# Pair stage: one row pair of sixteen by ScalarE in full F32, and the last similarities made by VectorE from PSUM

## The chip, the cores and the metric

One Trainium2 chip, all 8 cores. The metric is the device time of the slowest core in microseconds (us), the median of several executions. Engines are called TensorE (PE in the profile), VectorE (DVE), ScalarE (ACT), GpSimd (POOL) and SyncE (SP).

## The reference

A block of four parts on `x` of shape (4, 512, 512): attention A with a learned sparse mask, a feed-forward, attention B, the feed-forward again. The change touches attention A alone, and of it the mask and the first scores:

```
h    = xn @ W1.T                                   # (B, S, 128)
pair = relu(h[:, :, None, :] - h[:, None, :, :] + b1)     # every row i with every key j
pair = relu(pair @ W2.T + b2)                      # 128 -> 64
sim  = pair @ W3.T + b3; sim[diagonal] = 0         # (B, S, S)
mask = 0 for the 51 largest sims of each row, -inf elsewhere
scores = q k / sqrt(2) + mask; attn = softmax(scores); out = attn v ...
```

Two cores share a batch element; in this stage each core makes all 512 rows against 512 keys.

## The kernel before, in words

The pair stage goes over four row tiles of 128 rows. A tile has 16 steps r, and a step two groups g; group n = 32 tile + 2 r + g holds four rows, as two row pairs (`which` 0 and 1). A tile thus has 64 row pairs, called units here. `order_of_pairs` writes the order of all steps by hand; each engine's program (`tensor`, `vector`, `scalar`, `gpsimd`, `sync`) takes from it what concerns it, in that order, and engines meet at semaphores.

For each row the first layer's input is a tile `pair_in` of 128 features x 512 keys. VectorE makes it as a minimum of packed words (two F16 halves in 32 bits, L810); TensorE then runs three F16 products for each row of the unit (L689: high half, low half and low weights), six matmuls a unit. The other way is one row pair in full F32: ScalarE makes both rows (`act_row`, L912), and TensorE runs one F32 product for each row (L682; an F32 matmul shows as two entries, so four a unit). Before, ScalarE has unit (g = 1, which = 1) of every odd r, one of eight. ScalarE also reads each finished unit out of PSUM (L902, `mid_made`), and TensorE takes `pair_mid` into the similarities in a PSUM bank (`layer2`, L704), for two steps r at a time, after the odd r. `pair_in` has 20 rooms, five groups; VectorE waits on `pair_out` for a room, TensorE on `pair_in_made` for a group.

When a tile's similarities are complete, which is in the middle of step r = 1 of the next tile, ScalarE copies them (L921), GpSimd zeroes the diagonal (L943), and VectorE finds the largest 56 in seven rounds (`top`, L828 and L829: MAX8, then MATCH_REPLACE8), one round after each odd r from r = 3, and writes the mask (L831) in an eighth. GpSimd makes six `early_keys` (L952) in tile 3 once the third tile's similarities are masked. After the last tile nothing is left of the pairs, so ScalarE's copy, GpSimd's diagonal, seven rounds and the mask come one after another, while TensorE runs 48 filler matmuls (L202). Then the scores of attention A begin, with VectorE reducing them to row maxima (L1197), two reductions a head. The first reduction, scores (0, 0), needs only the first two tiles' masks and stands ahead of the last rounds. VectorE also zeroes PSUM bank 6 with a memset (L1200) behind the second reduction.

## Time and profile before

| what | value |
|---|---|
| median of 3 executions | 733.44 us (732.8 to 778.08) |
| profiled execution, its own time | 732.48 us |
| its span, slowest core (core 2) | 731.2 us (cores: 727.3 to 731.2) |
| TensorE busy, share of the span | 700.0 us, 96% |
| VectorE, ScalarE, GpSimd busy | 467.3, 427.1, 163.3 us |
| granted TensorE clock of the core | 0.993 |

The span runs from the first to the last instruction of one profiled core. Busy time is a sum of durations, in which overlapping instructions of one engine are merged; a busy TensorE is not one at its peak.

### The profile page before, as it was taken

To read this page: it belongs to the slowest core of one execution; us is meant where nothing else is said; L and a number is where in the kernel's file an instruction comes from. 1 tells how busy PE (TensorE), PEld (TensorE's weight loads), DVE (VectorE), ACT (ScalarE), POOL (GpSimd) and SP (SyncE) were. 2 spreads that over 40 slices of the span, in tenths; PEclk is the share of its full clock that TensorE was granted. 3 is DMA by queue.
4 is the path that set the end of the run, shared out by engine and by line. 5 is a ranking of instruction groups with operands and counts; after the bars stand their busy time and mean duration, and the time that the engine had idled before them with its cause. 6 is when DMAs were issued, how large, how long until landed. Compare 5 with 4: busy or idle time off the path is not lost.

```text
span 731.2 us, 11195 instructions; the slowest of 8 cores (727.3 to 731.2 us)
## 1 busy us (share of the span) xinstructions
PE 700.0 (96%) x4379; PEld 396.7 (54%) x4392; DVE 467.3 (64%) x877; ACT 427.1 (58%) x689; POOL 163.3 (22%) x112
## 2 busy tenths in 40 slices
PE   6999999999999998899999899999998999998998
PEld 3353434334343343444453368888886554557997
DVE  4867869979997996876764275444345345546333
ACT  1678898888888881466676544333331234644542
POOL 2000000000006006986000015433220310006551
PEclk8999999999999999999999999999999999999999
DMA  4023000000000000000000065222331390039300
GB/s 105 1 51 124 1 2 1 1 1 2 1 1 1 1 3 0 1 1 1 2 1 2 0 225 219 104 87 87 100 117 43 74 185 2 2 100 330 131 2 29
DMA packets 11590, 39.16 MB, mean 54 GB/s; under 512 B 3361, under 2 KB 3889, under 8 KB 11026
## 3 DMA queue, kind: packets, MB, share of 16 engines
q1 hardware_dynamic: 10962, 37.89, 16.2%
q10 hardware_dynamic: 576, 0.56, 0.3%
q8 instruction: 35, 0.57, 0.3%
q14 instruction: 17, 0.14, 0.1%
HBM read 32.33 MB, written 0.52 MB: 45 GB/s over the span
## 4 chain that ended last, share of the span: by engine, by line
PE 87%; DVE 8%; ACT 2%; DMA 1%; issue 1%; POOL 0%; SPq 0%; DVEq 0%; ACTq 0%
PE ps L689 20%; PE ps L1458 18%; PE ps L1468 9%; PE ps L704 8%; PE ps L1165 4%; PE ps L1130 4%; PE ps L1108 4%; PE ps L682 4%; PE ps L1758 3%; PE ps L1814 2%; PE ps L1767 2%; PE ps L202 2%; DVE pair_in L810 1%; PE ps L1799 1%; PE ps L1777 1%
## 5 line engine op out<-in xcount | busy, mean ns | idle before, releaser
L810 DVE TENSOR_SCALAR pair_in<-key_words,row_words 128x512 f32<-128x512 f32 x448 | 184.8, 489 | 17.9 <-PE ps L689 17.1
L902 ACT ACTIVATE pair_mid<-ps,row_bias 128x512 f32<-128x512 f32 x224 | 147.8, 688 | 30.9 <-PE ps L689 26.4
L689 PE MATMUL ps<-pair_in,w_hi 128*64 128x512 f16 x896 | 145.2, 389 | 1.1 <-DVE pair_in L810 1.0
L1197 DVE TENSOR_REDUCE maxes<-ps 128x2 f32<-128x1024 f32 x64 | 75.0, 1220 | 34.2 <-PE ps L1108 34.2
L689 PEld LDWEIGHTS ps<-pair_in,w_hi 128*64 128x64 f16 x896 | 50.5, 108 | 75.3 <-DVE pair_in L810 16.1
L689 PE MATMUL ps<-pair_in,w_lo 128*64 128x512 f16 x448 | 87.9, 387 | 0.0
L1240 ACT ACTIVATE ex<-ps 128x512 f32<-128x512 f32 x112 | 61.2, 595 | 28.6 <-PE ps L1130 27.6
L1556 POOL TENSOR_TENSOR ffn_up_lo<-ffn_raw,ffn_up_hi 128x1024 fp32r<-128x1024 f32 x18 | 43.6, 2427 | 121.9 <-ACT ffn_up_hi L1530 121.9
L1509 DVE TENSOR_TENSOR ffn_down_lo<-ffn_raw,ffn_down_hi 128x512 fp32r<-128x512 f32 x32 | 47.4, 1482 | 26.7 <-ACT ffn_down_hi L1535 26.6
L704 PE MATMUL ps<-pair_mid,w_slide 128*32 128x512 f32 x512 | 61.6, 598 | 0.0
L1498 DVE TENSOR_TENSOR ffn_inner<-ffn_silu,ps 128x512 f32<-128x512 f32 (+1 forms) x32 | 17.7, 554 | 63.6 <-PE ps L1458 63.0
L1548 ACT ACTIVATE ffn_in_hi<-ffn_inner 128x512 fp32r<-128x512 f32 (+1 forms) x32 | 16.8, 525 | 71.1 <-DVE ffn_inner L1498 71.1
L943 POOL TENSOR_SCALAR_AFFINE_SELECT sim<-sim 128x512 f32<-128x512 f32 x3 | 1.8, 615 | 197.4 <-ACT sim L921 197.4
L202 PE MATMUL ps<-filler,ident_bf 128*128 128x512 bf16 x150 | 38.6, 402 | 7.1 <-POOL w_slide L599 2.6
L912 ACT ACTIVATE pair_in<-key_part,row_part 128x512 f32<-128x512 f32 x64 | 42.3, 711 | 0.0
L1468 PE MATMUL ps<-ffn_down_hi,ffn_in_hi 128*128 128x512 f32 x96 | 38.2, 398 | 2.6 <-DVE ffn_in_lo L1503 2.6
L1556 POOL TENSOR_TENSOR ffn_first_lo<-ffn_raw,ffn_first_hi 128x1024 fp32r<-128x1024 f32 x12 | 28.8, 2398 | 42.8 <-ACT ffn_first_hi L1530 42.8
L1468 PE MATMUL ps<-ffn_down_lo,ffn_in_hi 128*128 128x512 f32 x96 | 38.0, 396 | 0.0
L1468 PE MATMUL ps<-ffn_down_hi,ffn_in_lo 128*128 128x512 f32 x96 | 37.8, 394 | 0.0
L704 PEld LDWEIGHTS ps<-pair_mid,w_slide 128*32 128x32 f32 x512 | 13.4, 109 | 45.1 <-issue 45.1
L689 PEld LDWEIGHTS ps<-pair_in,w_lo 128*64 128x64 f16 x448 | 25.3, 108 | 21.1
L1542 ACT ACTIVATE ffn_silu<-ps 128x512 f32<-128x512 f32 (+1 forms) x32 | 15.5, 483 | 30.9 <-PE ps L1458 30.9
(247 smaller groups left out, 1172.3 us busy)
## 6 DMA issues: line engine op xcount, KB each, us to landing
ffn_raw<-in_w_ffn SPq DMA_DIRECT2D x32, 768.0 KB, 4.6
stack<-qk_halves SPq DMA_DIRECT2D x16, 192.0 KB, 4.2
wb_qk<-in_wb_qk SPq DMA_DIRECT2D x1, 2048.0 KB, 13.6
lam_in<-in_lambdas SPq DMA_DIRECT2D x1, 1024.0 KB, 6.5
wb_v<-in_wb_v SPq DMA_DIRECT2D x1, 1024.0 KB, 14.8
wb_proj<-in_wb_proj SPq DMA_DIRECT2D x1, 1024.0 KB, 17.0
stack<-qk_halves SPq DMA_DIRECT2D x8, 128.0 KB, 2.8
x<-in_x ACTq DMA_DIRECT2D x2, 256.0 KB, 6.3
```

The costliest lines, as they stand in the source:

```text
L202: k.nc.tensor.matmul(k.ps[:, bank, :], k.ident_bf[:, :], k.filler[:, :], start=True, stop=True)
L689: s = nc.tensor.matmul(ps[F2 * half:F2 * half + F2, bank + which, :], w_part[:, :], words.rearrange("p (s two) -> p s two", two=2)[:, :, o ...
L704: s = nc.tensor.matmul(ps[32 * c:32 * c + 32, SIM_BANKS[w], :], p.w3_slide[:, 30 - 2 * r:62 - 2 * r], p.pair_mid[:, n % NG, half, :], star ...
L810: s = nc.vector.tensor_scalar(p.pair_in[:, (4 * n + i) % N_PAIR, :], p.key_words[:, :], p.row_words[:, row:row + 1], None, ALU.min)
L902: nc.scalar.activation(p.pair_mid[:, n % NG, which, :], ps[:, bank + which, :], ACT.Relu, bias=bias).then_inc(p.mid_made, 1)
L912: s = nc.scalar.activation(p.pair_in[:, (4 * n + 2 + half) % N_PAIR, :], p.key_part[:, :], ACT.Relu, bias=p.row_part[:, row:row + 1], scal ...
L1197: nc.vector.tensor_reduce(maxes[:, 2 * pair:2 * pair + 2, n], ps[:, 2 * pair:2 * pair + 2, :], AX.X, ALU.max).then_inc(maxes_made, 1)
L1240: nc.scalar.activation(ex[:, i % N_EX, :], ps[:, EXP_BANKS[j], :], ACT.Exp, scale=2.0 ** -0.5).then_inc(ex_made, 1)
L1458: s = nc.tensor.matmul(ps[:, bank, 0:T], w_part[:, at_w:at_w + P], z_part[:, i, :], start=(m, i) == (0, 0), stop=(m, i) == (2, ND - 1))
L1468: s = nc.tensor.matmul(ps[:, OUT_BANK + t, :], i_part[:, u % 2, t * P:t * P + P], w_part[:, (u - first) % down_rooms, :], start=(u, m) == ...
L1509: nc.vector.tensor_tensor(down_lo[:, room, :], raw_of(f, u)[:, WU:WU + WD], down_hi[:, room, :].bitcast(F32), ALU.subtract).then_inc(f.dow ...
L1556: nc.gpsimd.tensor_tensor(up_lo(u), raw_of(f, u)[:, 0:WU], up_hi(u).bitcast(F32), ALU.subtract).then_inc(f.up_lo_made, 1)
```

## The change

ScalarE's full F32 unit is made for every fourth r (3, 7, 11, 15) only, so one unit of sixteen: four a tile for eight. The rows of r = 1, 5, 9, 13 go to VectorE and to three F16 products. The `act_row` ahead of tile 0 goes too. For the last tile, VectorE makes the similarities in one instruction from PSUM: (sum + b3 x scale) x off_diagonal; b3_scaled is one more tiny instruction in tile 0, and off_diagonal is set by GpSimd in tile 3, ahead of the early keys. The result is larger than before by a common factor, which doesn't change the order of the values. VectorE's program now has the last `sim` ahead of the mask of tile 2, which still stands in the list of rounds. The scores (0, 0) follow the last mask instead of standing ahead of the rounds, and one zero matmul of TensorE clears bank 6 in place of VectorE's memset.

```diff
@@ -314,13 +314,12 @@
             order.append((after[part],))
         if part in idle:
             order.append(("busy", SIM_BANKS[1], idle[part]))
-    order.append(("act_row", 0, 1))
     rounds, behind = [], []
     for tile in range(NT):
         for r in range(16):
             order.append(("pair", tile, r))
-            if r % 2 and (tile, r) != (NT - 1, 15):
-                order.append(("act_row", tile + (r + 2) // 16, (r + 2) % 16))
+            if r % 4 == 1:
+                order.append(("act_row", tile, r + 2))
             if r % 2:
                 for step in behind:
                     order.append(("layer2", *step))
@@ -332,6 +331,8 @@
             if r % 2 and rounds and (r > 1 or rounds[0][1] < tile - 1):
                 order.append(rounds.pop(0))
             order += [("project", part) for part in FIRST_LATER.get(r, ()) if tile == 0]
+            if (tile, r) == (NT - 1, 2):
+                order.append(("early_sim",))
             if tile == NT - 1 and 2 <= r < 2 + EARLY_KEYS:
                 order.append(("early_keys", r - 2))
     order += [("layer2", *step) for step in behind] + [("sim", NT - 1)]
@@ -344,7 +345,7 @@
     order = [("own_keys", c) for c in range(EARLY_KEYS, 10)] + [("values",)]
     order += [("own_keys", c) for c in range(10, len(COPIES))]
     maxima = [("scores", n, pair) for n in range(HA) for pair in range(2)]
-    order += [maxima.pop(0), ("busy", 5, 48)] + [("top", NT - 1, i) for i in range(8)]
+    order += [("busy", 5, 48), ("zero_out",)] + [("top", NT - 1, i) for i in range(8)] + [maxima.pop(0)]
     for t in range(NT):
         order += [maxima.pop(0), ("turn", t), ("busy", 5, 2)]
     order.append(("first_split",))
@@ -418,6 +419,8 @@
     a.wout_t = sb(mem, "wout_t", [KA + 1, D])
     a.last_sim = sb(mem, "last_sim", [P, S + PAD])
     a.last_best = sb(mem, "last_best", [P, 8])
+    a.off_diagonal = sb(mem, "off_diagonal", [P, S])
+    a.b3_scaled = sb(mem, "b3_scaled", [P, 1])
     a.small = signal("small_a")
     a.small_all = 16 * 4
     a.mask_made = signal("mask_made")
@@ -676,8 +679,8 @@
                 pe.wait_ge(p.pair_in_made, n + 1)
                 for which in range(2):
                     pe.wait_ge(p.mid_made, 2 * (n - 2) + which + 1)
-                    if r % 2 and g and which:
-                        pe.wait_ge(p.act_row_made, 8 * tile + r // 2 + 1)
+                    if r % 4 == 3 and g and which:
+                        pe.wait_ge(p.act_row_made, 4 * tile + r // 4 + 1)
                         for half in range(2):
                             s = nc.tensor.matmul(ps[F2 * half:F2 * half + F2, bank + which, :], p.w2_scaled[:, :],
                                                  p.pair_in[:, (4 * n + 2 + half) % N_PAIR, :], start=True, stop=True)
@@ -784,6 +787,7 @@
                 dve.wait_ge(p.row_upper_made, 2)
                 dve.wait_ge(p.scale_made, 2)
                 chain(nc.vector.reciprocal(p.out_scale[:, 1:2], p.out_scale[:, 0:1]))
+                chain(nc.vector.tensor_tensor(a.b3_scaled[:, :], p.b3_all[:, :], p.out_scale[:, 0:1], ALU.mult))
                 nc.vector.tensor_tensor(halves(p.row_words[:, P:S])[:, :, 0], p.row_part[:, P:S],
                                         halves(p.row_words[:, P:S])[:, :, 1], ALU.subtract).then_inc(p.words_made, 1)
             elif part == "qk_low":
@@ -804,13 +808,19 @@
             dve.wait_ge(p.words_made, 2 if tile == 0 else 3)
             for g in range(2):
                 n = 32 * tile + 2 * r + g
-                for i in range(2 if r % 2 and g else 4):
+                for i in range(2 if r % 4 == 3 and g else 4):
                     dve.wait_ge(p.pair_out, 2 * (n - N_PAIR // 4) + i // 2 + 1)
                     row = tile * P + 32 * (2 * g + i // 2) + 2 * r + i % 2
                     s = nc.vector.tensor_scalar(p.pair_in[:, (4 * n + i) % N_PAIR, :],
                                                 p.key_words[:, :], p.row_words[:, row:row + 1], None,
                                                 ALU.min)
                 s.then_inc(p.pair_in_made, 1)
+        elif (kind, *at) == ("sim", NT - 1):
+
+            dve.wait_ge(p.sim_made, NT)
+            dve.wait_ge(p.mid_read, 32 * NT)
+            nc.vector.scalar_tensor_tensor(a.last_sim[:, 0:S], ps[:, SIM_BANKS[(NT - 1) % 2], :], a.b3_scaled[:, 0:1],
+                                           a.off_diagonal[:, :], ALU.add, ALU.mult).then_inc(p.sim_copied, 1)
         elif kind == "top":
             tile, i = at
             sim, best = sim_of(tile), best_of(tile)
@@ -825,6 +835,8 @@
 
             if i < 7:
                 dve.wait_ge(p.sim_made, tile + 1)
+                if tile == NT - 1:
+                    dve.wait_ge(p.sim_copied, NT)
                 chain(nc.vector.max(best, sim))
                 chain(nc.vector.match_replace(sim, best, sim, TAKEN))
             else:
@@ -897,7 +909,7 @@
                     act.wait_ge(p.pair_out, 2 * n + which + 1)
                     rows = (tile * P + 32 * (2 * g + which) + 2 * r) // 2
                     bias = p.row_bias[:, rows:rows + 1]
-                    if r % 2 and g and which:
+                    if r % 4 == 3 and g and which:
                         bias = p.out_scale[:, 2:3]
                     nc.scalar.activation(p.pair_mid[:, n % NG, which, :], ps[:, bank + which, :], ACT.Relu,
                                          bias=bias).then_inc(p.mid_made, 1)
@@ -912,7 +924,7 @@
                 s = nc.scalar.activation(p.pair_in[:, (4 * n + 2 + half) % N_PAIR, :], p.key_part[:, :],
                                          ACT.Relu, bias=p.row_part[:, row:row + 1], scale=-1.0)
             s.then_inc(p.act_row_made, 1)
-        elif kind == "sim":
+        elif kind == "sim" and at[0] < NT - 1:
             tile, = at
             w = tile % 2
             act.wait_ge(p.words_made, 3)
@@ -932,7 +944,16 @@
             pool.wait_ge(p.scale_made, 1)
             nc.gpsimd.tensor_scalar(p.out_scale[:, 2:3], p.out_scale[:, 0:1], p.b2_twice[:, :], None,
                                     ALU.mult).then_inc(p.scale_made, 1)
-        elif kind == "sim":
+        elif (kind, *at) == ("early_sim",):
+
+            pool.wait_ge(p.sim_made, NT - 1)
+            nc.gpsimd.memset(a.last_sim[:, S:S + PAD], SENTINEL)
+            nc.gpsimd.memset(a.off_diagonal[:, :], 1.0).then_inc(k.pool_setup, 1)
+            pool.wait_ge(k.pool_setup, STACKS_EDGED + 1)
+            nc.gpsimd.affine_select(out=a.off_diagonal[:, :], in_=a.off_diagonal[:, :], compare_op=ALU.not_equal,
+                                    fill=0.0, base=(NT - 1) * P, pattern=[[-1, S]],
+                                    channel_multiplier=1).then_inc(p.sim_made, 1)
+        elif kind == "sim" and at[0] < NT - 1:
 
             tile, = at
             sim = sim_of(tile)
@@ -947,7 +968,7 @@
             c, = at
             pool.wait_ge(p.stacked, 16 * 12)
             pool.wait_ge(a.own_step_made, 1)
-            pool.wait_ge(p.sim_made, NT - 1)
+            pool.wait_ge(p.sim_made, NT)
             pool.wait_ge(a.own_keys_made, c)
             nc.gpsimd.tensor_scalar(a.early_keys[:, c, :], a.ks[:, COPIES[c][0] // CHUNK, :], key_factor(a, c), None,
                                     ALU.mult).then_inc(a.own_keys_made, 1)
@@ -999,7 +1020,6 @@
         signal(n) for n in ("edges_made", "mask_t_made", "maxes_made", "maxes_turned", "max_t_made", "ao_t_made"))
     sums_turned, ao_made, ao_turned, feat_made, out_done = (
         signal(n) for n in ("sums_turned", "ao_made", "ao_turned", "feat_made", "out_done"))
-    bank_zero = signal("bank_zero")
     in_place = [signal("maxima_even"), signal("maxima_odd")]
 
 
@@ -1086,6 +1106,9 @@
         step = (kind, *at)
         if kind == "busy":
             keep_busy(k, *at)
+        elif kind == "zero_out":
+
+            keep_busy(k, OUT_BANK, 1)
         elif kind == "turn":
             t, = at
             side_free(step)
@@ -1154,7 +1177,6 @@
             group, keys, j = at
             c, in_chunk = divmod(group, GROUPS)
             pe.wait_ge(v_aug_made, 4)
-            pe.wait_ge(bank_zero, 1)
             pe.wait_ge(ao_t_made, c)
             if 4 * group >= LAST_TURN:
                 pe.wait_ge(ex_made, nth_pair(4 * group + 3, keys) + 1)
@@ -1196,8 +1218,6 @@
             dve.wait_ge(scores_done, nth_scores(n, pair) + 1)
             nc.vector.tensor_reduce(maxes[:, 2 * pair:2 * pair + 2, n], ps[:, 2 * pair:2 * pair + 2, :], AX.X,
                                     ALU.max).then_inc(maxes_made, 1)
-            if at == (0, 1):
-                nc.vector.memset(ps[:, OUT_BANK, :], 0.0).then_inc(bank_zero, 1)
         elif kind == "divide":
             t, = at
             sums = ps[:, side_bank[step], 0:2 * P].rearrange("p (u c r) -> p u c r", u=2, r=32)
```

## Rows read from the trace of the kernel before

**Rows 1.** The page, part 4: the chain that ended last, share of the span by engine.
```profile
PE 87%; DVE 8%; ACT 2%; DMA 1%; issue 1%; POOL 0%; SPq 0%; DVEq 0%; ACTq 0%
```
**Rows 2.** Two windows of 30 us in the pair stage: busy of each engine, clock.
```profile
120.00:150.00 30.00, 30.00 (x250) 11.76 (x248) 29.72 (x73) 25.82 (x40) 0.00 (x0) 1.00 0.01 2
210.00:240.00 30.00, 29.69 (x244) 11.24 (x240) 24.87 (x53) 26.30 (x41) 11.35 (x8) 1.00 0.01 1
```
**Rows 3.** Timeline, TensorE, one period of four `pair` half steps: start, length, what.
```profile
125.21 0.42 PE L689 MATMUL ps<-pair_in,w_hi 128*64 128x512 f16 x2
...
129.96 1.03 PE L682 MATMUL ps<-pair_in,w_scaled 128*64 128x512 f32 x4
...
130.92 1.92 PE L704 MATMUL ps<-pair_mid,w_slide 128*32 128x512 f32 x16
...
132.78 0.41 PE L689 MATMUL ps<-pair_in,w_hi 128*64 128x512 f16 x2
```
**Rows 4.** Timeline, VectorE, the same stretch of tile 1.
```profile
119.74 5.64 DVE L810 TENSOR_SCALAR pair_in<-key_words,row_words 128x512 f32<-128x512 f32 x14
...
125.29 0.70 DVE L828 MAX8 best<-sim 128x8 f32<-128x517 f32 x1
...
126.82 5.64 DVE L810 TENSOR_SCALAR pair_in<-key_words,row_words 128x512 f32<-128x512 f32 x14
```
**Rows 5.** Timeline, three engines, the beginning of tile 3 (idle and its releaser in brackets).
```profile
223.64 0.41 PE L689 MATMUL ps<-pair_in,w_hi 128*64 128x512 f16 x2
...
225.19 0.70 DVE L828 MAX8 best<-sim 128x8 f32<-128x517 f32 x1 [4.16 <-POOL sim L943]
...
225.35 9.45 POOL L952 TENSOR_SCALAR early_keys<-ks,own_step 112x512 fp32r<-112x512 f32 x5 [0.20 <-POOL sim L943]
...
226.72 9.19 DVE L810 TENSOR_SCALAR pair_in<-key_words,row_words 128x512 f32<-128x512 f32 x14
...
234.39 0.41 PE L689 MATMUL ps<-pair_in,w_hi 128*64 128x512 f16 x2 [0.29 <-DVE pair_in L810]
...
234.90 1.61 POOL L952 TENSOR_SCALAR early_keys<-ks,own_head 112x512 fp32r<-112x512 f32 x1
...
237.35 5.64 DVE L810 TENSOR_SCALAR pair_in<-key_words,row_words 128x512 f32<-128x512 f32 x14
...
239.47 0.42 PE L689 MATMUL ps<-pair_in,w_hi 128*64 128x512 f16 x2
```
**Rows 6.** Timeline, the beginning of tile 0.
```profile
25.65 12.76 DVE L810 TENSOR_SCALAR pair_in<-key_words,row_words 128x512 f32<-128x512 f32 x32
...
32.60 1.02 PE L682 MATMUL ps<-pair_in,w_scaled 128*64 128x512 f32 x4
```
**Rows 7.** Timeline, from the last layer-two product to the running score maxima.
```profile
275.54 2.78 PE L704 MATMUL ps<-pair_mid,w_slide 128*32 128x512 f32 x24
...
278.42 0.78 ACT L921 ACTIVATE last_sim<-ps,b_all,out_scale 128x512 f32<-128x512 f32 x1 [2.07 <-PE ps L704]
...
280.50 1.23 DVE L1197 TENSOR_REDUCE maxes<-ps 128x2 f32<-128x1024 f32 x1 [7.35 <-PE ps L1108]
281.64 0.69 DVE L828 MAX8 last_best<-last_sim 128x8 f32<-128x517 f32 x1
...
292.34 0.59 DVE L831 TENSOR_SCALAR mask<-last_sim 128x512 bf16<-128x512 f32 x1
...
294.10 1.23 DVE L1197 TENSOR_REDUCE maxes<-ps 128x2 f32<-128x1024 f32 x1 [1.17 <-PE ps L1108]
...
295.82 9.07 DVE L1197 TENSOR_REDUCE maxes<-ps 128x2 f32<-128x1024 f32 x8
```
**Rows 8.** Three source lines: duration ns least/median/most, first and last start.
```profile
L792 DVE SCALAR_TENSOR_TENSOR qk_lo<-ps,b_qk,qk_hi x1: 743/743/743, 43.1 to 43.1; 128x512 fp32r<-128x512 f32 x1
...
L1262 POOL MEMSET v_aug<- x1: 1377/1377/1377, 286.4 to 286.4; 128x1536 f32 x1
...
L943 POOL TENSOR_SCALAR_AFFINE_SELECT last_sim<-last_sim x1: 614/614/614, 279.3 to 279.3; 128x512 f32<-128x512 f32 x1
```

## Prediction

> **What bounds the kernel now.** I read the page's chain first: 87% of the span is TensorE's and 8% VectorE's [rows 1]. So a change on another engine counts only where that engine holds TensorE up. The next view is the table of windows over the pair stage. In tile 1 TensorE is busy all of 30.00 us, but VectorE has 29.72 us of busy time too, and ScalarE 25.82 [rows 2]. By that number VectorE has nothing left to give. Busy time misleads here, as a row's duration (0.48) is longer than the distance to the next one, so the timeline decides. TensorE's period of four groups per `layer2` pair (steps r even and odd) runs from 125.21 to 132.78, 7.57 us [rows 3]. Its seven F16 units take 129.96 - 125.21 = 4.75, or 0.68 each; the F32 unit takes 130.92 - 129.96 = 0.96; the similarities take 132.78 - 130.92 = 1.86. VectorE's period is 126.82 - 119.74 = 7.08: fourteen rows in 5.64 (0.403 each) and a round, 126.82 - 125.29 = 1.53, less 0.09 of overlap [rows 4]. So VectorE has 0.49 us of slack in each period.
>
> The exception is tile 3. GpSimd's early keys run from 225.35 to 236.51, and the fourteen rows beside them take 9.19 us, 0.65 each, where they took 5.64 alone [rows 4, 5]. There TensorE waits 0.29 us for VectorE, and a period takes 239.47 - 231.20 = 8.27, where 231.20 is 223.64 plus a normal 7.57 minus a hundredth [rows 5]. In that window TensorE's busy time is down to 29.69 [rows 2]. At the end of the stage the chain is VectorE's: from the end of the last similarities at 278.32 to 292.34 + 0.59 only a copy, a diagonal, a reduction and the rounds are on the way [rows 7].
>
> **Conversions on TensorE.** Sixteen units of 32 turn from F32 to F16, and each saves 0.96 - 0.68 = 0.28 us where TensorE is the bound [rows 3]. The period with r = 1, 5, 9 or 13 becomes 7.29, the other stays 7.57; the pair lasts 14.86. Of the four in tile 0, the first brings nothing: the stage begins on VectorE, whose rows start at 25.65 and come every 0.403 [rows 6]. Group 3 had two of them, ready after 14 rows at 31.3, and TensorE took it at 32.60 - 0.68 = 31.92. Now it needs 16 rows, 25.65 + 6.45 + about 0.15 = 32.25. That is 0.33 later, and the unit is 0.28 shorter. Three in tile 0, four each in tiles 1 and 2 are left: 11 x 0.28 = 3.1 us saved, if VectorE keeps up.
>
> **Does it keep up in tiles 1 and 2?** Every second period has sixteen rows: 7.08 + 2 x 0.403 = 7.89 for 7.29 of TensorE's. The two together are 14.97 against 14.86. VectorE loses 0.11 in two periods where it gained 0.98. What it lives on is its lead after the round for which it waits at the beginning of a tile. By tile 3's rows it starts the next rows 226.72 - 223.64 = 3.08 after TensorE's period began, so the first group is ready at 3.08 + 1.61 + 0.1 = 4.8; TensorE wants it at 7.57, a lead of 2.8 [rows 5]. Tiles 1 and 2 have no early keys beside this. Within a period of 16 rows VectorE makes a group in 1.61 and TensorE eats it in 1.36, so the lead shrinks by 0.6 to 0.8, and the next period of 14 gives most of it back: 2.8, 2.2, 2.7, 2.1, 2.6, 2.0 at the starts of the periods, 1.2 at the thinnest. It is never zero. At the next tile's r = 1 the short mask stands in place of a round, which gives about 1 us back. VectorE then reaches the wait for the similarities about 0.5 to 1 us before they are there, where it stood 4.16 idle before [rows 5]. So no stall, and the cover is used up almost whole. If a row came every 0.42 instead of 0.403, TensorE would stall.
>
> **Tile 3.** GpSimd gets the ones (a memset of 512 columns, by L1262's 1536 in 1.377 about 0.46), 0.1 for the pad and the diagonal in 0.61 [rows 8] ahead of the early keys: about 1.3 us with its waits. They lie beside VectorE's MAX8 and MATCH_REPLACE8, which took 1.53 with early keys beside them and 1.53 without [rows 4, 5], so I price them at nothing for VectorE. But they push the early keys from 225.35 to about 226.65, end 237.8. They are wanted only after the last mask, so that itself costs nothing. VectorE's next rows are now sixteen, all beside early keys: 226.72 + 16 x 0.65 = 237.1. On the clock of the old trace, group 106 starts at 234.39 as before, group 107 (four rows now) at 237.2, F16 units and similarities follow, and the period ends at 237.2 + 1.36 + 1.86 = 240.4, where it ended at 239.47 [rows 5]. VectorE's round ends at 238.67, group 108 is ready at 240.4, with no lead. From here on every group costs TensorE 1.61 and not 1.36 until the `layer2` products let VectorE catch up: groups at 240.45, 242.05, 243.65, 245.0; end 248.5, where before it was 247.04. The next period (7.29 if free) ends at 255.8 (before 254.61), then 263.7 (262.18), 271.0 (269.8), and the last similarities start at 277.0, against 275.54 [rows 7]. So tile 3 comes out 1.45 us slower, where its conversions alone would make it 1.1 faster. Bounds: with no contention at all, -1.1 - 0.7 (the old stall too); with rows at the contended 0.65 for four more, +1.45 + 1.0. I take +1.45.
>
> The Trainium skill (SBUF — State Buffer, section SBUF: two separate sides) speaks harder against this change: the pair of ports that GpSimd and a two-port VectorE instruction share "is an exclusive lock, not a bandwidth split", and the loser waits for the other's whole instruction. The rows disagree in size: fourteen rows got through beside six early keys [rows 5]. One row per early key is what the rule would leave.
>
> **The end of the stage.** From the last similarities' end to the first MAX8 it was 281.64 - 278.32 = 3.32: ScalarE's copy, GpSimd's diagonal, then the reduction of scores (0, 0) [rows 7]. Now: a hop of 0.10, VectorE's instruction from PSUM, by the same kind at L792 0.74 [rows 8], and tile 2's mask, which was free before and now stands behind it, at most 0.59 as the last one [rows 7]: 1.4, so 1.9 saved. All engines wait for that mask; it is there 1.4 after the end, and before they had been let go at 1.2 to 1.5, so GpSimd's keys and the fillers start as before. The rounds stay 292.34 - 281.64 = 10.70, and 1.76 from the mask to the first reduction behind it [rows 7]. Then come two reductions at 9.07 / 8 = 1.13 where one and the memset took 295.82 - 294.10 = 1.72 [rows 7]. Head 1's reduction starts at 1.4 + 10.70 + 1.76 + 2.27 = 16.1 after the similarities' end, where it was 17.5: 1.4 saved. The zero matmul lies in the fillers' time, and TensorE's scores for the next pair lie beside the first reduction. Eight reductions follow back to back [rows 7], so this gain isn't given back at once. If tile 2's mask and the reduction cost more than I say, the gain is 0.7; if the mask overlaps, 1.8.
>
> b3_scaled (one column) lies in tile 0 where VectorE has no rounds, so nothing. No DMA is moved. ScalarE loses sixteen of its 32 pairs of rows, but it isn't the bound, with 25.82 busy of 30.00 [rows 2].
>
> **Sum.** -3.1 + 1.45 - 1.4 = -3.05 against the profiled execution's 732.48, so 729.4. The median stands 0.96 above that execution: 730.4.
>
> **Rivals.** (1) VectorE's cover holds even in tile 3, as the early keys' contention is weaker on the new order or it resumes sooner: -3.1 - 1.1 - 1.4 = -5.6, 727.8. For it: the only stall before was 0.29. Against it: two more contended rows cost 1.3 by themselves. Chance 0.15. (2) The end piece gives nothing, because something else opens the scores (keys, the placing of the maxima): -1.65, 731.8. Chance 0.14. (3) On the other side: VectorE becomes the bound of tiles 1 to 3 throughout. Two periods with rows at a distance d cost it 30 d + 2.88 against 14.86. At 0.43, 15.8, it is 0.9 behind in each, eats its lead of 1.2 at the thinnest point within each tile, and stalls about 1 us each in tiles 1 and 2 and 2.4 more in tile 3: +4.4 on the sum, so 734.8, slower than before. It comes out slower from about 0.42. For it: 29.72 busy of 30.00. Against: 5.64 for fourteen rows in period after period. Chance 0.13. (4) The F32 units weren't TensorE's own time but hid ScalarE's, and the saving isn't seen: -1.4 and a smaller loss in tile 3, about 732.5. Against: ScalarE has 25.82 busy of 30.00 with the F32 rows still on it [rows 2]. Chance 0.06. (5) A whole-instruction lock in tile 3, six rows by 237.8 and ten more at 0.403: 241.8 instead of 237.1, so +4.7, 735.1. Chance 0.02; this is the skill's rule above.
>
> **How the numbers follow.** My forecast has 0.50, 730.4 with a spread of its own from 729 to 732. The range takes in the first, second and fourth rival and the bounds of tile 3 and the end: 727.5 to 734.0, with 0.15 outside. A measurement of this kernel tells about 2% (14.7 us) from no change, and no case reaches that: faster 0.01, same 0.97, slower 0.02.
>
> **What would show it.** Sixteen F32 units in place of 32 and a pair of periods at 14.86 in tiles 1 and 2. VectorE's wait for the similarities down from 4.16 to about 1 or less in tiles 2 and 3. TensorE idle for VectorE by more than 1 us in tile 3 around the seventh and eighth group and little in tiles 1 and 2. MAX8 1.4 after the last similarities, and head 1's reduction 16.1 after them. I am wrong if rows come closer or further apart than 0.403 in the longer runs, if the contended rows aren't 0.65, or if the gain at the end is gone by the first exponentials.

## The result, and the profile after

The changed kernel takes 729.24 us (median of 10) against 733.02 for the kernel before in the same series. The ratio is 0.9953, with a 95% interval from 0.9943 to 0.9964, which is 2.6 to 4.2 us faster. That is too small to be called faster by the 2% bound, but a ratio of 1 lies well outside the interval. The profiled execution took 728.92 us, with a span of 727.7 on its slowest core (core 3), where it was 732.48 and 731.2.

The span can't be split by comparing one core before with one after. VectorE's first rows of the pair stage start anywhere from 20.9 to 25.7 us, from core to core. So I measured stretches inside each core. "Pairs" runs from VectorE's first `pair_in` row to the start of the last similarities matmul, "maxima" from there to the start of the last running maximum (the reduction).

| kernel | pairs, all 8 cores | maxima, the 8 cores | ratio to before |
|---|---|---|---|
| before | 252.1 | 115.1 to 115.2 in 3, 116.2 to 116.3 in 5 | |
| changed | 251.0 to 251.1 | 113.1 to 113.2 in 8 | 0.9953 (0.9943 to 0.9964) |
| pairs only | 250.7 | 115.1 to 115.2 in 2, 116.1 to 116.2 in 6 | 0.9982 (0.9972 to 0.9991) |
| end only | 252.4 | 113.1 to 113.2 in 8 | 0.9970 (0.9952 to 0.9988) |
| diagonal late | 250.6 to 250.7 | 113.1 to 113.2 in 8 | 0.9933 (0.9920 to 0.9947) |
| keys in tile 0 | 248.6 | 113.1 to 113.2 in 8 | 0.9912 (0.9899 to 0.9926) |
| no F32 rows | 256.2 to 256.3 | 113.1 to 113.2 in 8 | 1.0028 (1.0013 to 1.0043) |
| scores first | 251.0 to 251.1 | 115.0 to 115.1 in 7, 116.7 in 1 | 0.9989 (0.9980 to 0.9999) |
| F32 unit in the middle | 251.1 to 251.2 | 113.2 in 8 | 0.9948 (0.9934 to 0.9961) |
| best | 247.9 | 112.9 to 113.1 in 8 | 0.9910 (0.9896 to 0.9923) |

The ratios leave out executions in a slower state of the chip (the cores of one die or of both at a lower granted clock), and the first run with 58 fillers and the one with 38, further down, have none, as most of theirs were in it, in the stages behind the maxima, with four and six cores of their profiles. Their pair stage is within 0.1 us of the other runs' all the same.

So in every core the pair stage gave 1.0 us and the stretch to the maxima 2.0, or 3.1 where the core had been one of the five at 116.2 to 116.3. For the other three that is 3.0 in all. The ratio gives 3.4, and the 0.4 between is not placed; the starts and the stretches behind the maxima differ by more than that from core to core.

The page's chain after, to set beside [rows 1]:

```profile
PE 89%; DVE 6%; ACT 3%; DMA 1%; issue 1%; POOL 0%; DVEq 0%; ACTq 0%; SPq 0%
```

TensorE is still the bound. The two windows that answer to [rows 2]:

```profile
120.00:150.00 30.00, 30.00 (x256) 12.09 (x252) 29.72 (x73) 23.55 (x37) 0.00 (x0) 1.00 0.01 2
210.00:240.00 30.00, 28.14 (x240) 10.86 (x234) 28.70 (x61) 22.02 (x35) 12.70 (x10) 1.00 0.00 1
```

In tile 1 TensorE stays at 30.00 and VectorE at 29.72. This window can't show VectorE's new load: in both kernels VectorE works through it without a pause, 61 rows and four rounds. Over a whole tile it makes 120 rows where it made 112, and what is left of its wait at the beginning of the next tile shows that. In the window with the beginning of tile 3 TensorE has lost 1.86 us where it lost 0.31.

A pair of TensorE's periods in the timeline after, for [rows 3]:

```profile
106.64 0.42 PE L692 MATMUL ps<-pair_in,w_hi 128*64 128x512 f16 x2
...
112.20 1.92 PE L707 MATMUL ps<-pair_mid,w_slide 128*32 128x512 f32 x16
114.05 0.42 PE L692 MATMUL ps<-pair_in,w_hi 128*64 128x512 f16 x2
...
118.83 1.02 PE L685 MATMUL ps<-pair_in,w_scaled 128*64 128x512 f32 x4
119.78 1.92 PE L707 MATMUL ps<-pair_mid,w_slide 128*32 128x512 f32 x16
121.64 0.42 PE L692 MATMUL ps<-pair_in,w_hi 128*64 128x512 f16 x2
```

The all-F16 period lasts 114.05 - 106.64 = 7.41 and not 7.29; the other, with its F32 unit, is 121.64 - 114.05 = 7.59. A conversion is worth 0.18, not 0.28.

VectorE's waits for the similarities in tiles 2 and 3 and the beginning of tile 3, for [rows 5]:

```profile
160.49 0.70 DVE L840 MAX8 best<-sim 128x8 f32<-128x517 f32 x1 [1.20 <-POOL sim L964]
...
220.32 0.70 DVE L840 MAX8 best<-sim 128x8 f32<-128x517 f32 x1 [1.16 <-POOL sim L964]
...
221.85 10.72 DVE L814 TENSOR_SCALAR pair_in<-key_words,row_words 128x512 f32<-128x512 f32 x16
...
234.01 5.64 DVE L814 TENSOR_SCALAR pair_in<-key_words,row_words 128x512 f32<-128x512 f32 x14
```
The same stretch on GpSimd:
```profile
220.38 0.52 POOL L951 MEMSET off_diagonal<- 128x512 f32 x1
220.97 0.62 POOL L953 TENSOR_SCALAR_AFFINE_SELECT off_diagonal<-off_diagonal 128x512 f32<-128x512 f32 x1
221.78 9.68 POOL L973 TENSOR_SCALAR early_keys<-ks,own_step 112x512 fp32r<-112x512 f32 x5 [0.20 <-POOL off_diagonal L953]
231.56 1.61 POOL L973 TENSOR_SCALAR early_keys<-ks,own_head 112x512 fp32r<-112x512 f32 x1
```
And on TensorE:
```profile
218.77 0.42 PE L692 MATMUL ps<-pair_in,w_hi 128*64 128x512 f16 x2
...
226.33 0.42 PE L692 MATMUL ps<-pair_in,w_hi 128*64 128x512 f16 x2
...
229.83 0.41 PE L692 MATMUL ps<-pair_in,w_hi 128*64 128x512 f16 x2 [0.59 <-DVE pair_in L814]
...
232.62 0.41 PE L692 MATMUL ps<-pair_in,w_hi 128*64 128x512 f16 x2 [1.23 <-DVE pair_in L814]
...
235.95 0.42 PE L692 MATMUL ps<-pair_in,w_hi 128*64 128x512 f16 x2
...
243.77 0.42 PE L692 MATMUL ps<-pair_in,w_hi 128*64 128x512 f16 x2
```

The wait for the similarities, which is VectorE's spare time, has gone from 4.16 to 1.2, and TensorE waits 0.59 + 1.23 = 1.82 for rows that lie beside the early keys. The starts of the periods tell more than the two waits. From 226.33, the start of the period with both waits, to 235.95 it is 9.62 us, where such a period takes 7.41 elsewhere, and the next one takes 243.77 - 235.95 = 7.82 for 7.59 though no wait is listed in it. So 2.4 us are lost, and from there on the periods are as in tile 1.

The end of the stage after, VectorE, for [rows 7]:

```profile
274.83 0.75 DVE L822 SCALAR_TENSOR_TENSOR last_sim<-ps,b_scaled,off_diagonal 128x512 f32<-128x512 f32 x1 [3.90 <-PE ps L707]
275.50 0.42 DVE L843 TENSOR_SCALAR mask<-sim 128x512 bf16<-128x512 f32 x1
276.00 0.70 DVE L840 MAX8 last_best<-last_sim 128x8 f32<-128x517 f32 x1
...
286.71 0.82 DVE L843 TENSOR_SCALAR mask<-last_sim 128x512 bf16<-128x512 f32 x1
287.80 12.54 DVE L1219 TENSOR_REDUCE maxes<-ps 128x2 f32<-128x1024 f32 x11 [0.27 <-PE ps L1131]
```
And TensorE:
```profile
271.86 2.78 PE L707 MATMUL ps<-pair_mid,w_slide 128*32 128x512 f32 x24
276.12 10.74 PE L202 MATMUL ps<-filler,ident_bf 128*128 128x512 bf16 x49 [1.48 <-DVE last_sim L822]
286.69 0.59 PE L1129 MATMUL ps<-mask,ident_bf 128*128 128x512 bf16 x2
286.94 0.82 PE L1131 MATMUL ps<-early_keys,qs 96*128 96x512 f32 x2
```

From the similarities' end (271.86 + 2.78 = 274.64) to the first MAX8 it is 1.36 us, where it was 3.3. Eleven reductions in 12.54 are 1.14 each, so head 1's first reduction starts at 287.80 + 2.28 = 290.08, 15.4 after the end, where it was 17.5.

### The profile page after: what moved, and what is told of

The parts are those of the page before. It is cut to its first block, busy times and chain, and to the rows that moved or that the text cites. A ratio compares the mean times of both kernels' runs of the same rounds, so it can differ in the third digit from the quotient of the medians.

```text
span 727.7 us, 11257 instructions; the slowest of 8 cores (723.0 to 727.7 us)
## 1 busy us (share of the span) xinstructions
PE 698.1 (96%) x4425; PEld 395.6 (54%) x4425; DVE 480.8 (66%) x910; ACT 405.4 (56%) x656; POOL 163.9 (23%) x113
## 4 chain that ended last, share of the span: by engine, by line
PE 89%; DVE 6%; ACT 3%; DMA 1%; issue 1%; POOL 0%; DVEq 0%; ACTq 0%; SPq 0%
PE ps L692 21%; PE ps L1478 18%; PE ps L1488 9%; PE ps L707 8%; PE ps L1187 4%; PE ps L1153 4%; PE ps L1131 4%; PE ps L202 4%; PE ps L1778 3%; PE ps L1834 2%; PE ps L1787 2%; PE ps L685 2%; DVE pair_in L814 2%; PE ps L1819 1%; PE ps L1797 1%
## 5 line engine op out<-in xcount | busy, mean ns | idle before, releaser
L814 DVE TENSOR_SCALAR pair_in<-key_words,row_words 128x512 f32<-128x512 f32 x480 | 197.6, 489 | 12.1 <-PE ps L692 11.2
L914 ACT ACTIVATE pair_mid<-ps,row_bias 128x512 f32<-128x512 f32 x240 | 157.3, 688 | 52.6 <-PE ps L692 48.1
L692 PE MATMUL ps<-pair_in,w_hi 128*64 128x512 f16 x960 | 155.3, 389 | 2.6 <-DVE pair_in L814 2.5
L692 PEld LDWEIGHTS ps<-pair_in,w_hi 128*64 128x64 f16 x960 | 54.0, 108 | 81.7 <-DVE pair_in L814 20.0
L692 PE MATMUL ps<-pair_in,w_lo 128*64 128x512 f16 x480 | 94.0, 387 | 0.0
L1219 DVE TENSOR_REDUCE maxes<-ps 128x2 f32<-128x1024 f32 x64 | 74.9, 1221 | 26.0 <-PE ps L1131 26.0
L202 PE MATMUL ps<-filler,ident_bf 128*128 128x512 bf16 x157 | 41.4, 410 | 7.9 <-POOL w_slide L602 2.6
L692 PEld LDWEIGHTS ps<-pair_in,w_lo 128*64 128x64 f16 x480 | 27.0, 108 | 22.5
L1187 PE MATMUL ps<-ex,v_aug 128*12 128x512 f32 x232 | 34.2, 601 | 0.0
## 6 DMA issues: line engine op xcount, KB each, us to landing
wb_qk<-in_wb_qk SPq DMA_DIRECT2D x1, 2048.0 KB, 14.3
wb_proj<-in_wb_proj SPq DMA_DIRECT2D x1, 1024.0 KB, 17.5
```

What stands on the lines that cost most here:

```text
L202: k.nc.tensor.matmul(k.ps[:, bank, :], k.ident_bf[:, :], k.filler[:, :], start=True, stop=True)
L692: s = nc.tensor.matmul(ps[F2 * half:F2 * half + F2, bank + which, :], w_part[:, :], words.rearrange("p (s two) -> p s two", two=2)[:, :, o ...
L814: s = nc.vector.tensor_scalar(p.pair_in[:, (4 * n + i) % N_PAIR, :], p.key_words[:, :], p.row_words[:, row:row + 1], None, ALU.min)
L914: nc.scalar.activation(p.pair_mid[:, n % NG, which, :], ps[:, bank + which, :], ACT.Relu, bias=bias).then_inc(p.mid_made, 1)
L1187: s = nc.tensor.matmul(ps[32 * column:32 * column + 3 * GROUPS, OUT_BANK, :], v_aug[:, 2 * keys + j, n, :], values_of(n, keys, j), start=( ...
L1219: nc.vector.tensor_reduce(maxes[:, 2 * pair:2 * pair + 2, n], ps[:, 2 * pair:2 * pair + 2, :], AX.X, ALU.max).then_inc(maxes_made, 1)
```

## The experiments

The kernels ran beside the kernel before on the same chip. Where an expectation gives a time for the pair stage, it counts to the end of the last matmul, 0.6 us more than the table.

**Which part gives what.** The pairs alone are the edits of the diff with `act_row` or `r % 4` in them, on the kernel before; the end alone is the changed kernel with this:

```diff
+    order.append(("act_row", 0, 1))
-            if r % 4 == 1:
-                order.append(("act_row", tile, r + 2))
+            if r % 2 and (tile, r) != (NT - 1, 15):
+                order.append(("act_row", tile + (r + 2) // 16, (r + 2) % 16))
...
-                    if r % 4 == 3 and g and which:
+                    if r % 2 and g and which:
```

> The kernel before with the row pairs of the change alone (one F32 unit of sixteen); the last similarities and the order after them as before. Theory: from VectorE's first row to the last similarities' end the pair stage goes from 252.7 us to about 251.7, as in the changed kernel: tiles 0 to 2 gain 11 conversions at 0.20 us each (2.2) and tile 3 gives 1.2 back. From there on everything lies as before, so some 1.0 of the 3.4 us of the whole change. Rival: the ones and the diagonal of GpSimd in tile 3, which this kernel lacks, are what costs tile 3; then its pair stage comes out at 250.5 or less.

> The changed kernel with the F32 units back at one of eight; only the end piece is changed. Theory: the pair stage takes 252.7 us as before, give or take 0.1; head 1's first reduction comes 15.4 us after the last similarities' end, where it was 17.5; so about 2.0 us faster than the kernel before. Rival: the gain at the end needs TensorE's clock or keys of the changed kernel and shows as 1.4 or less.

Pairs alone: 1.4 us less pair stage and a ratio of 0.9982. End alone: 2.0 less in the maxima, but 0.3 more in the pair stage, ratio 0.9970. The two parts nearly add up: -1.4 + 0.3 = -1.1 for the pair stage, -1.0 measured together. The 0.3 to 0.4 was foreseen by no theory in full, and the end alone was to leave the pair stage within 0.1. By the expectation's count pairs alone is at 251.3, between the theory's 251.7 and the rival's 250.5. The timeline of pairs alone in tile 3 shows the cause, against the three fences of the changed kernel above:

```profile
223.22 0.70 DVE L827 MAX8 best<-sim 128x8 f32<-128x517 f32 x1 [1.19 <-POOL sim L942]
223.38 9.45 POOL L951 TENSOR_SCALAR early_keys<-ks,own_step 112x512 fp32r<-112x512 f32 x5 [0.20 <-POOL sim L942]
224.75 10.32 DVE L809 TENSOR_SCALAR pair_in<-key_words,row_words 128x512 f32<-128x512 f32 x16
...
232.42 0.42 PE L688 MATMUL ps<-pair_in,w_hi 128*64 128x512 f16 x2 [0.27 <-DVE pair_in L809]
...
235.13 0.42 PE L688 MATMUL ps<-pair_in,w_hi 128*64 128x512 f16 x2 [1.16 <-DVE pair_in L809]
```

Here the early keys start 0.16 us behind MAX8, and 1.4 us of them lies beside the round, which isn't slowed. In the changed kernel GpSimd's ones and diagonal take that place, and the keys lie beside rows alone: sixteen rows take 10.72 for 10.32, and TensorE waits 1.82 for 1.43.

**The ones and the diagonal.** The edits: `early_sim` at step 10 of tile 3 instead of 2, and the keys' wait on it taken back to the third tile's.

```diff
-            if (tile, r) == (NT - 1, 2):
+            if (tile, r) == (NT - 1, 10):
                 order.append(("early_sim",))
...
-            pool.wait_ge(p.sim_made, NT)
+            pool.wait_ge(p.sim_made, NT - 1)
```

> The changed kernel with GpSimd's ones and diagonal for the last tile set in step 10 of tile 3, behind the six early keys, and the keys starting as early as in the kernel before. Theory: what these two instructions cost is that the keys start 1.2 us later and so lie wholly beside VectorE's sixteen rows instead of partly beside its MAX8 and MATCH_REPLACE8; the sixteen rows go from 10.72 back to 10.32 us and the pair stage from 251.7 to 251.3 (0.4 less), as in the kernel with the pairs alone. Rival: their cost is nothing or lies elsewhere; then 251.7 stays.

Measured: pairs 250.7 for 251.1, the 0.4 expected, and the sixteen rows again take

```profile
221.88 10.31 DVE L814 TENSOR_SCALAR pair_in<-key_words,row_words 128x512 f32<-128x512 f32 x16
```

So instructions of GpSimd that slow nobody themselves cost 0.4 us by pushing others to a worse place.

**The early keys.** GpSimd makes them in steps 10 to 15 of tile 0; the `own_step` products move there, to step 9.

```diff
-            if tile == NT - 1 and 2 <= r < 2 + EARLY_KEYS:
-                order.append(("early_keys", r - 2))
+            if tile == 0 and 10 <= r < 10 + EARLY_KEYS:
+                order.append(("early_keys", r - 10))
...
-            pool.wait_ge(p.sim_made, NT)
```

> The changed kernel with GpSimd's six early keys made in tile 0 (steps 10 to 15) instead of tile 3, where VectorE has no rounds; the tiny products that they need are made in step 9 of tile 0. Theory, that tile 3's loss is VectorE's rows beside the early keys: TensorE's waits of 0.59 and 1.23 us in tile 3 go, tile 3 becomes 51.1 us from 53.1, the pair stage 249.7 from 251.7, and the kernel about 2.0 us faster than the changed one (near 727.2). In tile 0 the same rows get 0.65 us apart, but VectorE has 1 to 2 us free per period there, so no wait of TensorE. Rival: contention costs the same wherever it lies; then the pair stage stays at 251.7. Second rival: sixteen rows in every second period are what keeps tile 3 late, keys or not: then 251 or more.

Pairs 248.6, 2.5 us less. I had expected 2.0, from the two waits listed; it is the 2.4 us by which the two periods were longer. The window that had 28.14 us of TensorE before the move:

```profile
210.00:240.00 30.00, 30.00 (x256) 11.97 (x252) 28.61 (x71) 24.31 (x38) 1.79 (x4) 1.00 0.01 2
```

and the sixteen rows of tile 3, and the keys now in tile 0:

```profile
223.58 6.43 DVE L820 TENSOR_SCALAR pair_in<-key_words,row_words 128x512 f32<-128x512 f32 x16
```
```profile
62.13 9.44 POOL L970 TENSOR_SCALAR early_keys<-ks,own_step 112x512 fp32r<-112x512 f32 x5 [37.44 <-DVE own_step L790]
```

The rows come 0.40 apart again and behind the stage's first rows no wait of TensorE on them is listed in any tile. In tile 0 the keys cost TensorE nothing, where VectorE has time to spare, which rules out the first rival. The second one falls too: sixteen rows in every other period go on in tile 3, and it is on time.

**The lead.** No F32 unit at all.

```diff
-            if r % 4 == 1:
-                order.append(("act_row", tile, r + 2))
...
-                for i in range(2 if r % 4 == 3 and g else 4):
+                for i in range(4):
```

> The changed kernel with no F32 unit at all: VectorE makes every row. VectorE's period with a round is 7.89 us, TensorE's all-F16 period is 7.38 (7.29 if an F16 unit ahead of the similarities cost 0.68 and not 0.78). Theory of the lead: each tile begins with 2.8 us of lead and loses 0.5 in each period with a round, so TensorE stalls about 1 to 2 us in tile 1 and in tile 2 and 4 or more in tile 3: the pair stage about 255 us, 3 to 4 longer than the changed kernel's 251.7, and the kernel slower than the changed one, near 732. Rival, that the F32 units are what costs and VectorE isn't the bound: the pair stage goes to about 248.5.

Pairs 256.2, 5.2 us more than the changed kernel, and slower than the kernel before (1.0028). In its list of waits from 30 us to the end of the stage TensorE's own is (us in total, times, longest)

```profile
PE ps L689 <- DVE pair_in L811: 4.0, 4, 1.2
```

All four lie in tile 3. The starts of two periods in tile 2 show more than that:

```profile
182.44 0.42 PE L689 MATMUL ps<-pair_in,w_hi 128*64 128x512 f16 x2
...
190.31 0.41 PE L689 MATMUL ps<-pair_in,w_hi 128*64 128x512 f16 x2
```

That is 7.87 us, VectorE's 7.89 and not TensorE's 7.38. Tile 1 takes 59.2 us, without a loss, tile 2 takes 62.1, and tile 3 loses most. So one F32 unit of sixteen is near the edge: with one of eight TensorE spends more on the slower product, with none VectorE becomes the bound. The theory of the lead had 1 to 2 us of stall in tile 1, where none came, and the whole stall came out 1 to 2 us larger than it gave.

**What a conversion is worth.** The F32 unit becomes the first unit of its group, so that an F16 unit is last ahead of the similarities.

```diff
-                    if r % 4 == 3 and g and which:
+                    if r % 4 == 3 and g and not which:
...
-                for i in range(2 if r % 4 == 3 and g else 4):
+                for i in range(2 if r % 4 == 3 and g else 0, 4):
```

> The changed kernel with the F32 unit as the first unit of its group instead of the last one ahead of the similarities, so every period ends on an F16 unit. Theory of the mis-sized term: an F16 unit ahead of the F32 similarities takes 0.78 us, elsewhere 0.68, while the F32 unit takes 0.96 in either place; each of the sixteen periods gets 0.10 longer, 1.2 us in tiles 0 to 2 and somewhat less in tile 3, pair stage 252.9 to 253.3 for 251.7. Rival: the F32 unit costs the 0.10 at its own beginning instead, or the saving of a conversion is 0.20 everywhere: then the pair stage stays within 0.3 of 251.7.

Pairs 251.1 to 251.2, unchanged: the rival holds. Its timeline:

```profile
118.79 1.02 PE L685 MATMUL ps<-pair_in,w_scaled 128*64 128x512 f32 x4
119.65 0.39 PE L692 MATMUL ps<-pair_in,w_hi 128*64 128x512 f16 x2
...
120.42 1.92 PE L707 MATMUL ps<-pair_mid,w_slide 128*32 128x512 f32 x16
```

The F32 unit takes 0.86 here and the F16 unit behind it 0.77. About 0.1 us belongs to whatever stands ahead of the similarities, and not to F32. The true saving is 0.86 - 0.68 = 0.18, as the periods have it.

**The order of the scores.**

```diff
-    order += [("busy", 5, 48), ("zero_out",)] + [("top", NT - 1, i) for i in range(8)] + [maxima.pop(0)]
+    order += [maxima.pop(0), ("busy", 5, 48), ("zero_out",)] + [("top", NT - 1, i) for i in range(8)]
```

> The changed kernel with scores (0, 0) ahead of the fillers and the last rounds again, as in the kernel before. Theory: VectorE then waits for TensorE's scores (about 1.2 us) and makes the reduction (1.1) before the rounds, and after the last mask TensorE's scores (0, 1) come 0.7 later than (0, 0) do now, less one reduction (1.1) there: head 1's first reduction 17.3 us after the last similarities' end for 15.4, so about 1.9 us slower than the changed kernel. Rival: the order is worth nothing, and the gain at the end is that of VectorE's instruction from PSUM alone: then 15.4 to 15.9.

The reductions around the rounds in this kernel:

```profile
278.94 1.23 DVE L1219 TENSOR_REDUCE maxes<-ps 128x2 f32<-128x1024 f32 x1 [1.40 <-PE ps L1131]
...
292.37 5.80 DVE L1219 TENSOR_REDUCE maxes<-ps 128x2 f32<-128x1024 f32 x5 [1.16 <-PE ps L1131]
```

Head 1's first reduction starts at 292.37 + 1.14 = 293.5, 17.2 us after the similarities' end at 276.3, for 15.4. The maxima are 115.0 to 115.1 in seven cores, 1.9 of the 2.0 us given back, and the ratio is 0.9989, which is about the pair stage's 1.0 us. So VectorE's copy from PSUM with the old order gains next to nothing. Whether the new order alone would pay, with ScalarE's copy, was not run.

**The hole in TensorE's work.** The kernel before with 58 fillers, the changed kernel with 38, and the first of the two again.

```diff
-    order += [maxima.pop(0), ("busy", 5, 48)] + [("top", NT - 1, i) for i in range(8)]
+    order += [maxima.pop(0), ("busy", 5, 58)] + [("top", NT - 1, i) for i in range(8)]
```

> The kernel before with 58 filler matmuls beside the last rounds instead of 48, nothing else. TensorE's 2.2 us of idle time ahead of the last mask is then filled (ten fillers are 2.1 us). Theory of the hole: in five of eight cores of the kernel before, the granted clock was at the lower level for some 3 us right behind that hole, and the way from the last similarities to the last running maximum took 116.2 us for 115.2; with the hole filled it is 115.2 in all eight, the pair stage stays, and the kernel is 0.5 to 1 us faster than before. Rival: the clock falls there by something else in the changed kernel (no reduction ahead of the rounds, or VectorE's copy); then the 116.2 stays in several cores.

> The changed kernel with 38 fillers instead of 48, which leaves TensorE idle for 2.1 us ahead of the last mask; the scores (0, 0) then lie beside the rounds' end, so 2.1 us may be split around them. Theory of the hole: the granted clock falls to the lower level behind it in several cores, and these take 114.2 or more for 113.2 from the last similarities to the last running maximum; about 0.5 to 1 us slower than the changed kernel. Rival: 113.2 in all eight cores.

> The kernel before with 58 fillers once more, for its time: 115.2 us from the last similarities to the last running maximum in all eight cores, and 0.5 to 1 us faster than before if the slowest core is one of those with the hole, nothing if it isn't.

The kernel before on core 3, in windows (the third number from the end is the granted clock):

```profile
287.00:288.80 1.80, 0.01 (x1) 0.02 (x2) 1.66 (x4) 0.00 (x0) 1.71 (x2) 1.00 0.00 0
288.80:292.40 3.60, 3.60 (x12) 2.03 (x12) 1.71 (x2) 0.60 (x1) 3.41 (x3) 0.53 0.00 0
292.40:296.00 3.60, 3.60 (x26) 2.28 (x26) 3.36 (x3) 2.04 (x4) 3.36 (x3) 1.00 0.00 0
```

TensorE is idle for 2.2 us ahead of the last mask's products, and when it starts again the clock is at 0.53, near the lower of its two levels (1.2 GHz), over the next 3.6 us, and back at 1.00 (2.4 GHz) behind them. With 58 fillers, and with 48 in the changed kernel, core 3 in the window from 283 to 296:

```profile
283.00:296.00 13.00, 12.84 (x68) 6.17 (x66) 11.50 (x18) 3.33 (x5) 11.81 (x17) 1.00 0.01 2
```
```profile
283.00:296.00 13.00, 12.95 (x69) 6.33 (x67) 12.55 (x16) 3.33 (x5) 11.90 (x16) 1.00 0.01 3
```

With 58 fillers the maxima are 115.1 to 115.2 in all sixteen cores of the two profiles. With 38 in the changed kernel three cores of eight are at 114.5 to 114.6 and the others at 112.9 to 113.1; the three are among the six named under the result. Four kernels have a hole. It is 2.2 to 2.3 us in the kernel before and with the pairs alone, and there 11 of 16 cores lost 1.0 to 1.1 us; with 38 fillers it is 2.0, and 3 of 8 lost 1.5 to 1.6; with the scores first it is 1.9, and 1 of 8 lost 1.6. These 15 of 32 cores are also the only ones whose granted clock over the 3.6 us behind the hole was below 1.00 (0.53 to 0.64). In the kernels without the hole no core lost it. For the second run with 58 fillers the ratio is 0.9999 (0.9983 to 1.0015): the filled hole doesn't show in the metric, but the interval is wide enough to hold the 0.5 to 1 us expected. The slowest core decides it, and in the kernel before that was a core at 115.2 in the profiled execution.

**The best version.** Keys in tile 0, no F32 unit in tile 0, and tile 2's mask ahead of the last similarities.

```diff
-            if r % 4 == 1:
+            if r % 4 == 1 and tile:
...
-    order += [("layer2", *step) for step in behind] + [("sim", NT - 1)]
-    return order + rounds
+    order += rounds + [("layer2", *step) for step in behind] + [("sim", NT - 1)]
+    return order
```

> The kernel with the early keys in tile 0, and two more edits: no F32 unit in tile 0 (VectorE has no rounds there), and tile 2's mask ahead of the last similarities. Theory: four conversions at 0.20 less in tile 0, 0.4 less at the end, no new wait of TensorE: pair stage 248.4 for 249.2, head 1's reduction 15.0 after the similarities' end, and 1.2 us faster than the one with keys in tile 0 alone, near 725.6. Rival: tile 0 with early keys and all rows on VectorE runs out of lead, and TensorE waits there for 1 us or more.

> The best version once more on another run's conditions: ratio to the kernel before 0.991 again, within 0.0015.

725.96 us, ratio 0.9910, and again 0.9917 (0.9897 to 0.9937). Tile 0 gave 0.7 us of the 0.8 expected, four conversions at 0.18. The mask gave 0.47 at head 1's first reduction (14.97 for 15.44), but only 0.2 was left at the last running maximum. So 0.9 of the 1.2 us expected are there in the stretches. Against keys in tile 0 alone (0.9912) the ratio can't tell a difference; both are faster than the changed kernel.

## Why the prediction was right, and where not

The forecast of 730.4 was 1.2 above the median, the direction was right, and 3.05 us less was forecast where the ratio gives 3.4. But all three terms of the sum were off: -3.1 + 1.45 - 1.4 was forecast, and by the traces of the slowest cores it is -2.2 + 1.2 - 2.0. The mechanisms were right in kind; that the sum agrees within 0.1 us is luck, as the errors cancel.

- **Conversions on TensorE: mis-sized and miscounted.** Eleven at 0.28 were to give 3.1. From the second period's start (r = 2 of tile 0) to that of r = 2 in tile 3 the changed kernel takes 218.77 - 35.51 = 183.26, the kernel before 223.64 - 38.18 = 185.46, so 2.2. Twelve converted units lie in between, not eleven, so 0.18 each. The twelfth is that of r = 1 in tile 3. The sum for tile 3 starts at 223.64, behind it, and so this conversion stood in neither term. I read the F32 unit's price as the distance to the similarities' first matmul [rows 3], and 0.1 of it was theirs. A unit from the middle of a group would have shown the price, but the F32 unit never stood there. The one in tile 0 that should bring nothing brought nothing: its second period starts 12.58 after the first row, for 12.53. That the rest is seen at all speaks against the fourth rival, by which the F32 units only hid ScalarE's time.
- **VectorE's lead in tiles 1 and 2: right.** 0.403 for a row in runs of sixteen too, a wait for the similarities of 1.20 and 1.16 where 0.5 to 1 was forecast, and no wait of TensorE. So VectorE was not the bound there, as the third rival had it. The kernel with no F32 rows shows that this lead is all there is.
- **Tile 3: right in kind, its parts not.** It was to be 1.45 slower and is 53.09 - 51.90 = 1.19, from 218.77 and 223.64 to the last similarities. That is slower all the same, so the first rival falls. The sixteen rows took 10.72, 0.67 each for 0.65, and the period with them 9.62 for the 9.2 forecast. The trail behind it was shorter: 7.82 and then 7.38, 7.58 and 7.38, where 8.1, 7.3, 7.9 and 7.3 were forecast. Its three conversions gave 0.55 us and not 0.84. Why the trail was shorter was not tried; that TensorE's periods are 0.1 longer than thought helps VectorE to catch up. The failed step is "I price them at nothing for VectorE", said of the ones and the diagonal: they cost 0.4 by moving the early keys. I had worked out that they push the keys by 1.3 us, and had all sixteen rows lie beside the keys, but took no cost of the ones and the diagonal from it.
- **The end: right in kind, mis-sized.** The first MAX8 comes 1.36 after the similarities, 1.4 forecast. But "1.76 from the mask to the first reduction" failed. That was scores (0, 1), which need the last mask; (0, 0) needs two masks that were long there, so TensorE runs it at 286.69 and 286.94, beside VectorE's mask, and 287.80 - 286.71 = 1.09 is left. So 2.1 for 1.4. That this gain isn't given back by the keys or the placing of the maxima is shown by the maxima in all cores, and with it the second rival falls.
- **The lock.** By the Trainium skill (SBUF — State Buffer, section SBUF: two separate sides) a VectorE instruction in a two-port mode and one of GpSimd shut each other out for a whole instruction. No row tells in which mode the rows of `pair_in` run. If it is such a mode, the trace disagrees: one after the other, sixteen rows at 0.403 and five keys at 1.57, as the like of them takes at 286.56, would need 14.3 us, and they lay side by side in 10.72. Of VectorE instructions with at most one SBUF input outside those modes the Trainium skill says (same page, section Who interferes with whom) that they don't contend with GpSimd. Here the trace agrees: a round takes 1.53 beside the early keys and without them, and this is why the keys' start mattered.

## What to carry to other kernels

Price a moved or delayed instruction by what it will lie beside, not only by who waits for it: work of another engine can be free in one stretch and cost TensorE time in the next, and moving the early keys brought 2.5 us, nearly as much as the whole change. Measure a loss from the starts of equal periods, as the listed waits can miss a part of it. Take an instruction's price from the middle of a run of its kind, since the last one ahead of a change of shape carries that change. When a product is put behind a wait, ask which of its inputs are really late; one that needs only early inputs can fill the wait of the one that needs the late one.

## What the hardware showed that was not expected

A hole of 1.9 to 2.3 us in TensorE's work was enough for the granted clock to be at the lower level right behind it in about half of the cores (15 of 32; 11 of 16 where the hole was 2.2 us or more), and it cost such a core 1.0 to 1.6 us; the others had the same hole and kept the full clock. Filling it with ten more matmuls ended this in all 16 cores of two executions. The kernel's time still didn't move beyond its interval.

The stages behind have steps of a similar size. From the last running maximum to the first feed-forward's first product it is 35.7 us in some cores and up to 38.0 in others of one kernel. The last feed-forward takes 74.8 to 74.9 in some and 76.2 to 76.6 in others. The granted clock (third number from the end) differs there too. In the kernel with the diagonal late, core 1 has the 38.0 and the 76.2, core 2 the 35.7 and the 74.8. First core 1, then core 2:

```profile
400.00:404.00 4.00, 3.62 (x14) 0.95 (x17) 0.00 (x0) 3.58 (x4) 0.00 (x0) 0.74 0.00 0
655.00:660.00 5.00, 2.60 (x12) 2.14 (x12) 3.82 (x5) 2.20 (x5) 2.12 (x2) 0.79 0.94 310
```
```profile
400.00:404.00 4.00, 2.98 (x10) 1.23 (x8) 0.00 (x0) 3.61 (x4) 0.00 (x0) 1.00 0.00 0
655.00:660.00 5.00, 2.61 (x17) 2.23 (x16) 3.90 (x5) 2.15 (x4) 2.13 (x2) 1.00 0.99 301
```

In both stretches TensorE has idle time in both cores. That the lower clock makes these steps fits, but no run filled the gaps there.
